# A new prologue for windowed attention with routed experts: halves and chunks pipelined, the first chunk's genes and logs alone and first

## What was changed

All loads are issued without a wait, each weight piece into a stage of its own; layer norm runs in two halves, with odd rows on ScalarE; the low part of the tokens is taken by VectorE, straight from PSUM; squares are taken by ScalarE; chunk 0 alone gets its norms, logs and unit vectors ahead of the routing, and the norms and logs of chunks 1 to 3 go into the head (`rest_*`), as do the splits of two weight pieces. The bias of the values is carried through the output projection into the output bias once, and `build`, now plain copies, moves to GpSimd. The head is eight slots long instead of seven.

```diff
-        SLOTS_AHEAD = 7
+        SLOTS_AHEAD = 8
-            "build": (1.11, SEQS),
+            "build": (0.20, SEQS),
         head_only = [
-            (2.14, ("unit_genes", 0, 1)), (1.40, ("unit_turn", 0, 1)), (1.88, ("unit_high", 0, 1)),
...
-            (1.21, ("expert_weights", 0, 1)), (2.48, ("expert_gates", 0, 1)),
-            (2.68, ("gates_turn", 0, 1)), (3.83, ("gates_keep", 0, 1)), (0.67, ("gates_store", 0, 1)),
+            (0.10, ("expert_weights", 0, 1)), (0.20, ("expert_gates", 0, 1)),
+            (1.42, ("gates_turn", 0, 1)), (2.30, ("gates_keep", 0, 1)), (0.30, ("gates_store", 0, 1)),
+            (2.20, ("piece_rest", 5, 1)), (2.30, ("piece_rest", 6, 1)),
+            (2.80, ("rest_norms", 0, 1)), (2.70, ("rest_roots", 0, 1)), (3.35, ("rest_logs", 0, 1)),
+            (2.60, ("rest_turn", 0, 1)), (3.50, ("rest_keep", 0, 1)), (2.40, ("rest_store", 0, 1)),
+            (3.70, ("unit_genes", 0, 1)), (2.85, ("unit_turn", 0, 1)), (4.20, ("unit_high", 0, 1)),
...
# SyncE
-            sp.dma_start(proj_b[:, :], bias_in.partition_broadcast(P)).then_inc(consts_in, 16)
-            sp.dma_start(wo_b[:, :], out_bias_in.partition_broadcast(P)).then_inc(consts_in, 16)
-            for i, (_, _, source) in enumerate(pieces):
-                if i >= 2:
-                    sp.wait_ge(piece_low, i - 1)
-                sp.dma_start(up_stage[:, i % 2, 0:source.shape[1]], source).then_inc(up_ld[i % 2], 16)
+            sp.dma_start(gene_b0[:, :], bias_in[0:D].partition_broadcast(P)).then_inc(proj_in, 16)
+            token_load(2)
+            token_load(3)
+            for i, (_, _, source, stage) in enumerate(pieces):
+                sp.dma_start(stage, source).then_inc(w_in[i], 16)
+                if i == 0:
+                    sp.dma_start(value_b[:, :], bias_in[D:2 * D].rearrange("(p o) -> p o", o=1)).then_inc(consts_in, 16)
+                    sp.dma_start(wo_b[:, :], out_bias_in.partition_broadcast(P)).then_inc(consts_in, 16)
+                    sp.dma_start(wo[:, :], attn_out_in).then_inc(wo_in, 16)
...
# GpSimd
-            for t in range(1, TILES, 2):
-                nc.gpsimd.tensor_scalar(xn[:, t, :], x[:, t, :], moments[:, t, 0:1], rstd[:, t:t + 1],
-                                        ALU.subtract, ALU.mult).then_inc(xn_odd, 1)
-            for q in range(CHUNKS):
-                nc.gpsimd.tensor_tensor(x_lo[:, cols], xT[:, cols], x_hi[:, cols].bitcast(f32),
-                                        ALU.subtract).then_inc(x_lo_kept, 1)
-                piece_rest(q)
+            for i in range(5):
                 piece_rest(i)
...
# ScalarE
+            root(0)
+            odd_rows(0)
+            keep_tokens(0)
+            root(1)
+            keep_tokens(1)
+            odd_rows(1)
+            keep_high(0)
+            keep_high(1)
+            keep_tokens(2)
+            square_genes(0)
+            keep_tokens(3)
+            keep_high(2)
+            gene_roots(0)
+            square_genes(1)
+            keep_high(3)
+            split(0)
+            gene_logs(0)
+            square_genes(2)
+            square_genes(3)
+            unit_high(0)
+            act.wait_ge(logs_turned, 1)
+            nc.scalar.activation(turned_log[0:64, 0, :], TB[0:64, 0:P], ACT.Copy).then_inc(logs_kept, 1)
             for q in range(CHUNKS):
+                keep_values(q)
+            for i in range(1, 5):
+                split(i)
             act.wait_ge(shifted, 1)
             nc.scalar.activation(prob, shifted_logits, ACT.Exp).then_inc(prob_ready, 1)
+            split(5)
+            split(6)
...
# VectorE
+            norm_rows(0)
+            norm_rows(1)
+            dve.wait_ge(ordered, 5)
+            keep_low(0)
+            keep_genes(0)
+            keep_low(1)
+            keep_genes(1)
+            sum_squares(0)
+            keep_low(2)
+            gene_norms(0)
+            unit_genes(0)
+            keep_genes(2)
+            keep_low(3)
+            keep_genes(3)
+            unit_low(0)
+            for q in range(1, CHUNKS):
+                sum_squares(q)
...
+            dve.wait_ge(bias_turned, 1)
+            nc.vector.tensor_tensor(wo_b[:, :], H1[:, 0:D], wo_b[:, :], ALU.add).then_inc(out_bias, 1)
...
# TensorE
+            turn_tokens(0)
+            turn_tokens(1)
+            pe.wait_ge(ordered, 5)
+            project_genes(0)
+            turn_tokens(2)
+            project_genes(1)
+            turn_tokens(3)
+            project_genes(2)
+            project_genes(3)
+            project_values(0)
             turn_unit(0)
+            project_values(1)
+            pe.wait_ge(half_ready, 1)
+            pe.wait_ge(x_lo_kept, CHUNKS)
+            turn_logs(TB[:, 0:P], range(0, CHUNK_TILES)).then_inc(logs_turned, 1)
+            project_values(2)
+            project_values(3)
...
+            nc.tensor.matmul(H1[:, 0:D], value_bb[:, :], wo[:, :], start=True, stop=True).then_inc(bias_turned, 1)
...
+                        if todo is head:
+                            pe.wait_ge(piece_low, up_piece[k] + 1)
```

More of the change, by code:

```diff
@@ L86, in windowed_attention_and_routed_experts @@
         down_lo = sb("down_lo", [P, PAIRS, D], f32r)
[L90 to L97, removed]
+        gene_b0 = sb("gene_b0", [P, D])
+        value_b = sb("value_b", [P, 1])
         wo = sb("wo", [P, D])
@@ L120, in windowed_attention_and_routed_experts @@
         corr = [sb(f"corr{i}", [P, QUAD, BANDS * P]) for i in range(2)]
-        corr2_first = sb("corr2_0", [P, QUAD, BANDS * P])
+        corr2 = [sb(f"corr2_{i}", [P, QUAD, BANDS * P]) for i in range(2)]
         sums = [sb(f"sums{s}", [P, 2, SEQ_TILES, HEADS, HD + 1]) for s in range(SEQS)]
@@ L171, in windowed_attention_and_routed_experts, with flat @@
         mixed = stage_flat[:, G_RING * CHUNK:(G_RING + 1) * CHUNK].rearrange("p (a b) -> p a b", a=2)
-        corr2 = [corr2_first, sb("corr2_1", [P, QUAD, BANDS * P])]
         squares = xn
-        unit = xn
+        def flat(buf):
+            return buf.rearrange({3: "p a b -> p (a b)", 4: "p a b c -> p (a b c)"}[len(buf.shape)])
+        stage_c, stage_r, stage_d, stage_p = flat(corr2[1][:, :, :]), flat(row_log[1][:, :, :, :]), flat(
+            corr[1][:, :, :]), flat(planes[1][:, :, :].bitcast(f32))
+        pieces = [(flat(up_hi[:, a:b]), flat(up_lo[:, a:b]), flat(up_in[:, a:b]), stage) for a, b, stage in (
+            (0, 6, stage_c), (16, 17, stage_r[:, 0:256]))]
+        pieces += [(flat(down_hi[:, a:b]), flat(down_lo[:, a:b]), flat(down_in[:, a:b]), stage) for a, b, stage in (
+            (16, 17, stage_r[:, 256:384]), (0, 8, stage_d[:, 0:1024]), (8, 16, stage_p[:, 0:1024]))]
+        pieces += [(flat(up_hi[:, a:b]), flat(up_lo[:, a:b]), flat(up_in[:, a:b]), stage) for a, b, stage in (
+            (6, 11, up_stage[:, 0, :]), (11, 16, up_stage[:, 1, :]))]
+        up_piece = [next(i for i, (a, b) in ((0, (0, 6)), (1, (16, 17)), (5, (6, 11)), (6, (11, 16))) if a <= k < b)
+                    for k in range(PAIRS)]
+        down_piece = [next(i for i, (a, b) in ((2, (16, 17)), (3, (0, 8)), (4, (8, 16))) if a <= k < b)
+                      for k in range(PAIRS)]
+        unit = genes
         c_flat = corr[0][:, :, :].rearrange("p a b -> p (a b)")
@@ L296, in windowed_attention_and_routed_experts @@
         proj_in, consts_in, wo_in = sem("proj_in"), sem("consts_in"), sem("wo_in")
-        up_ld = [sem(f"up_ld{i}") for i in range(2)]
+        w_in = [sem(f"w_in{i}") for i in range(len(pieces))]
+        xn_shift, squared, spread, bias_turned, out_bias = (sem(n) for n in (
+            "xn_shift", "squared", "spread", "bias_turned", "out_bias"))
         piece_high, piece_low = sem("piece_high"), sem("piece_low")
@@ L320, in windowed_attention_and_routed_experts @@
             "gates_turned", "gates_kept", "logs_turned", "logs_kept"))
-        gates_stored, logs_stored = sem("gates_stored"), sem("logs_stored")
+        gates_stored = sem("gates_stored")
+        logs_stored = [sem(f"logs_stored{i}") for i in range(2)]
         gate_ld = [sem(f"gate_ld{i}") for i in range(G_RING)]
@@ L402, in run @@
                         sp.wait_ge(damped.sem, damped.after(c, QUAD * (g - L_RING) + QUAD - 1))
+                        if todo is head and g == 1:
+                            sp.wait_ge(piece_low, 3)
                         src = logs_dram[bass.ds(c * CHUNK_TILES + s * SEQ_TILES, SEQ_TILES),
@@ L468, in _ @@
             nc.gpsimd.memset(fresh_expert[:, :, 0:1], 0.0).then_inc(made, 1)
-            for s in range(SEQS):
-                nc.gpsimd.memset(key_query[s][:, :, :, :].bitcast(f32), 0.0).then_inc(cleared, 1)
+            nc.gpsimd.memset(key_query[0][:, :, :, :].bitcast(f32), 0.0).then_inc(cleared, 1)
+            pool.wait_ge(proj_in, 32)
+            for src, dst in ((proj_w, gene_w), (gene_b0, gene_b)):
+                for half in range(2):
+                    span = slice(half * D // 2, (half + 1) * D // 2)
```

(140 more changed lines are left out.)

229 lines of the change are left out of this document (103 added, 126 removed).

## The program it belongs to

```python
g, v = xn @ Wg.T + bg, xn @ Wv.T + bv                 # 16 heads of 8
corr = (g_i . g_j) / (|g_i| |g_j| + 1e-8)             # per head
corr = (corr * mask + 1) / 2                          # causal, window of 128
gene_means = mean_j(corr); denom = gene_means + 0.5
fitness = 1 / (denom * sum_i(1 / denom))
attn = softmax(corr * fitness, masked)
attention = (attn @ v) @ Wo.T + bo

scores = softmax(xn @ Wg_ffn)                         # 32 experts, top 4, capacity 4*P/E
y = sum over the chosen experts of w * swiglu(xn, W1[e], W2[e], W3[e])
z = swiglu(xn, Ws1, Ws2, Ws3)
out = x + attention + (y + z)
```

## Baseline

| | |
|---|---|
| median of 3 runs | 393.48 us (393.12 to 394.43) |
| the profiled execution, its own time | 393.49 us |
| its span in the profile | 391.7 us |
| TensorE (PE) busy | 299.9 us, 77% |
| VectorE (DVE) busy | 280.6 us, 72% |
| ScalarE (ACT) busy | 246.7 us, 63% |
| GpSimd (POOL) busy | 233.1 us, 60% |
| mean granted TensorE clock | 0.909 |
| moved by DMA | 48.54 MB |

### One profiled run, no edit

One profiled execution on the slowest core, in us unless ns is written; L12 is line 12 of the kernel. 1 busy time (PEld: TensorE's weight loads), 2 busy tenths in 40 slices (PEclk: granted clock), 3 DMA queues, 4 the chain that ended last, 5 costly groups with the idle time before them and its releaser, 6 DMA issues.

```text
span 391.7 us, 8441 instructions
## 1 busy us (share of the span) xinstructions
PE 299.9 (77%) x2204; PEld 203.7 (52%) x2204; DVE 280.6 (72%) x536; ACT 246.7 (63%) x574; POOL 233.1 (60%) x369
## 2 busy tenths in 40 slices
PE   0570213667699899879998997789989979998982
PEld 0570003544466576546675674546656746675651
DVE  4499965546459878746698786557987867789583
ACT  1273322654687679476967893858588939875830
POOL 8977221425577478355885792656766918775730
PEclk9997555688699899998999999989999999999996
DMA  6123216248754752823647546434554554645100
GB/s 196 54 61 113 80 68 174 55 136 227 191 147 114 190 125 77 237 73 95 153 109 200 138 88 208 110 92 131 123 165 134 134 161 132 153 114 115 56 0 27
DMA packets 30433, 48.54 MB, mean 124 GB/s; under 512 B 3776, under 2 KB 11200, under 8 KB 30400
## 3 DMA queue, kind: packets, MB, share of 16 engines
q1 hardware_dynamic: 30400, 48.20, 46.2%
HBM read 44.65 MB, written 3.54 MB: 123 GB/s over the span
## 4 chain that ended last, share of the span: by engine, by line
PE 44%; DVE 22%; issue 11%; DMA 9%; POOL 4%; ACT 4%; SPq 3%; DVEq 1%; ACTq 0%; POOLq 0%
PE H L1117 8%; PE U L1061 7%; PE H L1118 5%; PE H L1119 5%; DMA row_log<-logs_dram 4%; PE S L1038 3%; PE Y L1130 3%; DVE xT L869 3%; PE Y L1132 3%; PE Y L1131 3%; DMA up_stage<-gates_dram 2%; DVE xn L713 2%; DMA wo_b<-out_bias_in 2%; DVE corr L848 2%; PE TA L1074 1%
## 5 line engine op out<-in xcount | busy, mean ns | idle before, releaser
L546 POOL TENSOR_TENSOR xT<-xT,up_stage 128x512 f32<-128x512 f32 x64 | 93.1, 1454 | 82.2 <-DVE xT L869 68.4
L848 DVE SCALAR_TENSOR_TENSOR corr<-damp,S 128x384 f32<-128x384 f32 x128 | 66.4, 548 | 40.1 <-PE S L1040 19.2
L535 POOL TENSOR_SCALAR_AFFINE_SELECT damp<-damp 128x256 f32<-128x256 f32 x128 | 61.8, 483 | 44.9 <-ACT damp L617 44.4
L1117 PE MATMUL H<-x_hi,up_hi 128*128 (+1 forms) x136 | 67.1, 494 | 24.5 <-DVE xT L869 12.9
L615 ACT ACTIVATE damp<-row_log,key_log 128x256 f32<-128x256 f32 x128 | 64.1, 501 | 19.5 <-DMA row_log<-logs_dram 15.7
L641 ACT ACTIVATE corr<-corr 128x384 f32<-128x384 f32 x128 | 66.0, 516 | 6.4 <-DVE corr L848 6.0
L824 DVE TENSOR_TENSOR hidden_lo<-xT,hidden_hi 128x512 fp32r<-128x512 f32 x68 | 61.1, 898 | 2.8 <-ACT hidden_hi L632 1.1
L1118 PE MATMUL H<-x_lo,up_hi 128*128 (+1 forms) x136 | 56.4, 415 | 0.0
L869 DVE TENSOR_TENSOR xT<-xT,H 128x512 f32<-128x512 f32 x68 | 46.4, 682 | 13.8 <-ACT xT L653 6.3
L653 ACT ACTIVATE xT<-H 128x512 f32<-128x512 f32 x68 | 40.3, 593 | 25.2 <-DVE xT L869 14.3
L1119 PE MATMUL H<-x_hi,up_lo 128*128 (+1 forms) x136 | 56.2, 413 | 0.0
(11 more groups left out here) (148 smaller groups left out, 456.5 us busy)
## 6 DMA issues: line engine op xcount, KB each, us to landing
row_log<-logs_dram SPq DMA_DIRECT2D x32, 512.0 KB, 5.6
up_stage<-gates_dram SPq DMA_DIRECT2D x128, 128.0 KB, 4.7
key_query<-planes_dram SPq DMA_DIRECT2D x48, 128.0 KB, 3.4
planes_dram<-planes SPq DMA_DIRECT2D x4, 512.0 KB, 4.0
up_stage<-up_in SPq DMA_DIRECT2D x3, 512.0 KB, 7.6
x<-tokens_in SPq DMA_DIRECT2D x4, 256.0 KB, 4.0
tokens_out<-x SPq DMA_DIRECT2D x4, 256.0 KB, 2.4
up_stage<-up_in SPq DMA_DIRECT2D x1, 640.0 KB, 3.8
```

The lines of the kernel that those rows point to most:

```text
L535: nc.gpsimd.affine_select(out=t[:, 0:3:2, :], in_=t[:, 0:3:2, :], compare_op=ALU.is_ge, fill=outside, base=0, pattern=[[0, 2], [1, P]], ch ...
L546: nc.gpsimd.tensor_tensor(hidden[hidden_slot[k]], hidden[hidden_slot[k]], gate_row[slot][:, :], ALU.mult).then_inc(gated_done.sem, 1)
L848: nc.vector.scalar_tensor_tensor(out=corr[g % 2][:, h, :], in0=damp[k % T_RING][:, :, :].rearrange("p a b -> p (a b)"), scalar=1.0, in1=S[ ...
L1117: nc.tensor.matmul(bank[:, :], up_hi[:, k, which, :], xs_hi, start=True, stop=False)
```

## Forecast, written ahead of the run

The prediction took a serial chain, slowest in VectorE's order of work, to bound the kernel where the change acts, not an engine's total. Sum: 393.5 - 20.5 + 1.5 + 5 - 3 = 376.5 us, range 369 to 385.

## Timing with the edit

Faster: a run takes 3.8% less time than it did.

| | before | after |
|---|---|---|
| median time, us | 393.71 (393.12 to 394.43) | 378.59 (377.53 to 379.82) |
| ratio, with its 95% interval | | 0.9616 (0.9581 to 0.9651) |
| span of the profiled execution, us | 391.7 | 375.8 |

A forecast was written before the change was run, and what follows sets the result against it.

The forecast's parts named there:

- a prologue that wins 20.5: Before the attention: taking the first chunk out of VectorE's queue lets damping start at about 45.5, 20.5 us earlier.
- a head that gives back 3.5 net: Routing and expert gates charged 1.5 us, splits and table loads in the head 5 us, gate rows credited 3 us.
- the loop itself should hardly change: In the loop behind the head: no gain or loss was put into the sum.
- The first unit vector was forecast for 24: In the prologue: chunk 0's unit vector at 24 us, its plane store at 32 instead of 52.63.
- the squares of chunk 3 hold ScalarE's copy back: In the prologue: ScalarE copies chunk 0's high plane only after chunk 3's squares, putting the plane store at 32 us.
- the tail from the store to the first damping, 13.3 us, stays: Between plane store and first damping: these 13.3 us were to stay as before.
- the 45.5 of the forecast: At the end of the prologue: damping can start at about 45.5 us, 20.5 us earlier than before.
- the expert gates, for which 1.5 us were charged: Behind the unit vector: routing, about 11 us, and expert gates end near 48 us, at a charge of 1.5 us.
- two weight pieces, 3.3 us each: In the head: two weight pieces split there, about 3.3 us each on GpSimd, part of the 5 us charge.
- the charge for the roots and logs: In the head: three chunks' roots and logs bring about four ScalarE table loads of 1.283 us, within the 5 us charge.
- The credit of 3 us for gate rows: In the head: gates are turned a slot earlier, against GpSimd's 13.8 us wait for gate rows; 3 us credited.
- The feared way to be slower: In the head: splits, roots and logs stall ScalarE and GpSimd in turn for over 20 us: 396 us, chance 0.03.

## Review

### Why the prediction came near in its number and was wrong in its parts

The forecast was 376.5 us, made of a prologue that wins 20.5, a head that gives back 3.5 net and a loop that doesn't change. The time was 378.6 us. Start and head together were to win 17.0 us and had won 5.7 at the 17th correlate; the loop was to win nothing and won 10.8. The sum is close because these two errors nearly cancel, which is luck.

**The main cause of the outcome was not forecast.** Of the 15.9 us between the two profiled spans, 10.8 us were won at the two taken back edges of the loop, where VectorE's program branches back to the loop's start (of the 128 correlates, the operation that joins scores and damping, from the 41st to the 49th 19.1 us before and 14.3 after, from the 73rd to the 81st 20.3 and 14.4). The step that failed is "the loop itself should hardly change". Before, VectorE's sequencer stood still for 2.9 us behind each branch and for 3.8 us a little later, with nothing to wait for that the profile shows; after, for 0.3 us. In each of these holes the trace has a fetch of instructions; in the kernel after it has none of that kind at either edge. It isn't the schedule: with 24 increments of a semaphore that nobody waits for at the start of VectorE's program, and nothing else changed, the kernel before lost both holes and took 386.8 us instead of 394.0. The changed kernel with its head one slot shorter had the holes again and took 398.6 us at its fastest (median 405.9), and with the 24 increments on top 378.1. What the change did here was to move the loop in VectorE's program, by a longer prologue and head, and to make it shorter, by taking `build`, plain copies, out. The idle time was there to be read in the trace before: VectorE's timeline from 172 and from 248 us on has rows of 2.17, 2.54, 2.14 and 2.57 us that end in "issue", and the forecast took that stretch as given. The later two (start, us, line, what, idle before):

```profile
251.69 0.69 DVE L869 TENSOR_TENSOR xT<-xT,H 128x512 f32<-128x512 f32 x1 [2.14 <-issue]
...
256.14 1.02 DVE L848 SCALAR_TENSOR_TENSOR corr<-damp,S 128x384 f32<-128x384 f32 x2 [2.57 <-issue]
```

**Where the loop lies.** VectorE's recorded instructions, numbered from its program's start in program order (two correlates that stand ahead of the branch start behind it and are counted ahead of it):

| kernel | loop, first to last | holes | q14 packets | time, us |
|---|---|---|---|---|
| before | 181 to 467 | behind the branch and behind the 191st | 24 | 393.7 |
| before, 24 more ahead | 205 to 491 | none | 14 | 386.8 |
| changed, head of 7 slots | 191 to 459 | behind the branch and behind the 191st | 24 | 405.9 (fastest 398.6) |
| changed, head of 7 slots, 24 more ahead | 215 to 483 | none | 14 | 378.1 |
| changed | 201 to 470 | none | 14 | 378.6 |

In both kernels with holes the second one lies behind the same record, the 191st, although the loops begin ten apart. The Trainium skill, Runtime: NRT & Kernel Launch, section Instruction fetch mechanics, says that most engines, TensorE not among them, hold two pages of 256 instructions, and that a taken branch to a page outside them waits until it is fetched. The trace agrees, with 2.9 us for the branch and 3.8 to 5.2 us more at the second hole: if the 191st is the last of a block of 256 that is such a page, the next block ends behind the 447th, so that both loops with holes touch three blocks, and the other three begin behind the first edge and touch two.

The fetches themselves are in the traces, as packets of 8 KB on the queue for instructions that the page calls q14. In the kernel before one starts at 173.46 us, 0.95 us behind the branch, and one at 177.74 in the second hole, and at the other edge at 249.50 and 253.80. With the head of 7 slots it is 167.78 and 172.02, then 252.91 and 257.96: again one in each hole. The three kernels without holes have no packet on this queue from 167 to 317 us, a stretch with both edges. A packet doesn't name the engine that it is for; that these are VectorE's follows from where they lie and from their coming and going with the 24 increments.

**What a hole of VectorE costs.** In the 20 us around the first edge TensorE worked 15.6 us before and 19.5 us after, at a granted clock of 0.91 and 1.00; with the head of 7 slots 13.5 us at 0.74. TensorE runs dry behind the hole (busy for 0.32 of the two microseconds from 174 in the kernel before), and a little later works at the lower of its two levels (1.2 of 2.4 GHz, granted 0.50 from 178 to 180). Measured against the kernel after, in the kernel before the first edge cost 4.8 us, as much as VectorE's idle time there (2.17 and 2.54), and the second 6.0 us for 2.14 and 2.57; with the head of 7 slots the edges cost 9.3 and 9.7 us for 6.57 and 7.28 us of idle time, so that more was lost than the hole. How much of the excess is the clock's was not isolated.

**The start: right up to the store, wrong in the tail.** The first unit vector was forecast for 24 and its plane store for 32; they came at 25.5 (begun at 23.7) and 31.24. That the squares of chunk 3 hold ScalarE's copy back was right too. But "the tail from the store to the first damping, 13.3 us, stays" failed: it took 23.0 us (31.24 to 54.27). The store had left, yet SyncE's first load of keys and queries went out at 44.54, right behind TensorE's wait for the choice of experts at 44.41: the load waits for the scores' semaphore, whose opening increment stands behind that wait in TensorE's program. Before, the first of these loads went out at 56.65, right behind the store's landing at 56.63, and the increment held nothing up; the new order put routing behind the unit vector and made it the gate. With this increment moved up the load went out at 33.23, damping started at 44.1, near the 45.5 of the forecast, and the kernel took 371.1 us instead of 378.6. So 11.7 us of the 20.5 came true at the first damping, and the expert gates, for which 1.5 us were charged and which should have ended near 48, ended at 51.1.

**The head: the right suspects, under-priced.** It was to give back 5 us for two weight pieces, 3.3 us each, and four table loads. The pieces took 5.8 us together, near enough; what failed is the charge for the roots and logs and the waits around them. The head gave back all 11.7 us up to the ninth correlate. There were six table loads of 1.283 us instead of the one of before, VectorE waited 4.2 us for the root and then took 2.8 us for a clamp of 192 columns, while GpSimd worked on the weight pieces until 63.7; ScalarE in turn waited 4.9 us for the correlate that stands behind the clamp. With the roots, norms and logs of chunks 1 to 3 done before the head, the ninth correlate came 7.3 us earlier; the remaining 4.4 us weren't tested. The credit of 3 us for gate rows was the right way too, if the 5.7 us regained there are its: GpSimd's wait of 13.8 us for them is gone, and the changed kernel regains that much between the ninth and the seventeenth correlate; this was read from the two traces and not isolated.

**The sum as measured:** 11.7 at the first damping, 11.7 given back, 5.7 regained, 10.8 at the back edges, and 0.6 lost in the rest of the span, 15.9 us. The feared way to be slower, ScalarE and GpSimd each waiting on the other in the head for over 20 us, was not seen: the head lost 11.7 us, and the waits read there are between VectorE and ScalarE, 4.2 and 4.9 us.

### What to carry to other kernels

Ask for the time behind every taken branch, on every engine: a hole that ends in "issue" in the first microseconds of a loop's turn is a matter of where the loop lies, and a handful of idle instructions ahead of it may be worth more than a new prologue; recheck it after every edit, as a head one slot shorter cost 20 us here at the least. The count of instruction packets on the page shows it too (24 with the holes, 14 without). When steps are put in a new order, also walk through the opening increments of the semaphores: one that stands behind a wait which used to be free can gate another engine's first load (7.5 us here). Group functions of different tables where ScalarE is idle, not between dampings (7 us here for five loads and the waits around them).

### What the runs showed of the hardware

- A taken back edge costs VectorE 0.26 to 0.28 us with its loop well placed, and 2.86 to 2.89 us, plus a second hole of 3.8 to 5.2 us (kernel before and head of 7 slots) one to eleven instructions later, with it badly placed. In each hole lies one packet of 8 KB of the queue for instructions, and the page counts 24 of that queue's packets in place of 14. TensorE, with a loop of about 1140 records, went on within 0.06 us in all of them; ScalarE, with 290, in 0.21 us.
- A very small operation of VectorE took 2.7 us beside GpSimd. In the changed kernel the same operation on 8 columns took 2.69 us while GpSimd filled key_query and v, ending at 10.89 us as these fills did (10.86), and 0.17 us in the second half of layer norm, when GpSimd was idle. Two others of 8 columns beside the same fills took 0.17 us, and no run isolates what makes the difference:

```profile
8.20 2.69 DVE L782 TENSOR_SCALAR newton<-newton 128x8 f32<-128x8 f32 x1
...
15.67 0.17 DVE L782 TENSOR_SCALAR newton<-newton 128x8 f32<-128x8 f32 x1
```

- A table load, by which ScalarE gets the functions that it is to compute next, took 1.283 us every time. The Trainium skill, ScalarE: Activation LUTs, section What ACT_TABLE_LOAD costs, gives the same 1283 ns and adds a drain of about 1380 ns; here the ACTIVATE behind a load began 0.01 us after it (60.34 behind 59.05 and 1.28), and no such drain was seen.
